# Two graph attention layers on eight cores: another order for TensorE, split guard sums, score rows by way of DRAM, and node rows loaded later

## The chip, the cores and the metric

The kernel runs on the 8 NeuronCores of one Trainium2 chip, four on each die. All cores run the same program on their own arrangement of the data and don't talk to each other: each computes the whole first layer for all 4096 nodes (its result is needed everywhere in the second) and the second layer for its own 512 nodes. A core has TensorE (PE in the rows; PEld are its weight loads), VectorE (DVE), ScalarE (ACT), GpSimd (POOL) and SyncE (SP), each with its own instruction stream, and 16 DMA engines that serve both DMA queues used here (POOL's for the edges, SP's for all else). The metric is the device time in microseconds of the slowest core.

## What is computed

For each layer, with `adj` a 4096 x 4096 matrix of 0 and 1:

```python
Wh, We = x @ W, entity @ W                       # layer 0; layer 1 has h @ W.T for both
scores = (Wh @ a1)[:, None] + (We @ a2)[None, :]
e = where(scores > 0, scores, 0.2 * scores)
e = where(adj > 0, e, NEG_BIG)
attention = softmax(e, axis=1)
x = layernorm(x + elu(attention @ entity + x))   # layer 0
x = layernorm(x + elu(attention @ Wh))           # layer 1
```

N = M = 4096 nodes and entities, 64 features, everything in float32 but the adjacency matrix, which the kernel takes as bf16.

## The kernel before

**Tiling.** The 4096 queries (rows of `adj`) are cut into G = 8 groups of B = 512, the 4096 keys into T = 32 tiles of 128. A step k is one tile of keys (on the partitions) against one group of queries (along the free dimension); n = k // 32 is the group and jt = k % 32 the tile. Groups 0 to 7 are layer 0, and the ninth (n = 8) is layer 1 for the core's own 512 queries; it is cut again into a first part of 24 tiles (called FIRST, SPLIT = 24) and a last of 8 (LAST). 288 steps in all.

**One step on four engines.** VectorE writes the score of the tile into one of BANKS = 5 PSUM banks (L863: the row `s_row` of the group's query scores, copied to all partitions, maximum with the key's column, minimum with the edges). TensorE adds a row `u_rows` to it, `fill` (L1230). ScalarE takes the exponential into one of 20 `probs` buffers, `exp_step` (L557). TensorE multiplies it with the values, `use` (L1248), and with ones for the denominator, `count` (L1261, four steps at a time). VectorE may write the score of step k when the exponential of step k - 5 is done; ScalarE waits for the fill, the fill for the score. TensorE's order is written out by hand. Up to n = 7 it goes in rounds of eight tiles: fills of three, `use` of four, what stands `beside`, fills of three, `count` of eight, what stands beside, fills of two, `use` of four. The ninth group goes in rounds of four tiles: fills of two, `use`, fills of two, `count`.

**What a group needs beside its steps.** For a softmax that can't overflow, each group needs a bound on its scores. `guard_sums(m)` (L1203) multiplies all 32 edge tiles of group m with `guard_weights`: 32 matmuls into the bank `sums` (or a bank `acc` if m - 1 is in LATE = (0, 1, 7)). ScalarE copies them out together with the denominators of the group before (`keep_sums`, L611), TensorE transposes them (`turn_sums`, L1221), and VectorE makes `u_wide` from them in `guard`, one step of it behind each score from tile 17 (24 in LATE groups) on. `spread_u` (L1327) makes the group's row `u_rows`. The row `s_row` of group n + 1 comes from `spread_s` (L1312: `nodes_T`, loaded by SP, times `query_weights`) at tile 16 or 24 of group n, and ScalarE's copy `keep_s` (L574). `guard(m)` also needs the queries' scores as columns, `s_col`: `other_queries` on VectorE (L725 product, L730 sum) makes them for groups 1 to 7, one instruction behind each of the tiles 5, 7, ... 21 of group 0, from the node rows `x`. `turn` (L1282, for group 7 and the ninth L1285) transposes a group's result. GpSimd then computes `attend`, `normalise` and `make_keys` for groups 0 to 6; VectorE does it for group 7 in `last_results`, two of its steps behind each tile from 9 on of the ninth group, since the ninth group's last tiles are the keys that group 7 gives.

**DMA.** POOL loads the edges of each group in four chunks of 1 MB into three slots; group g + 3 goes where group g was. SP loads weights, entities (`values`), `nodes_T`, and the node rows `x` in two pieces: 4 tiles at the start, the other 28 when the third edge chunk of group 0 is in.

## Time and profile before

| | |
|---|---|
| time, median of 3 runs | 357.64 us (356.17 to 358.4) |
| profiled execution, its own time | 359.4 us |
| its span (slowest core, core 6) | 357.3 us |
| spans of the 8 cores | 352.8 to 357.3 us |
| TensorE busy | 308.4 us (86%), 1938 matmuls |
| VectorE busy | 281.7 us (79%), 541 instructions |
| ScalarE busy | 210.2 us (59%) |
| GpSimd busy | 173.5 us (49%) |
| POOL's DMA queue | 33.56 MB, 57.2% of 16 engines |
| SP's DMA queue | 3.38 MB, 3.6% of 16 engines |
| chain that ended last | PE 50%, DVE 21%, DMA 12%, issue 11% |

The span runs from the first to the last instruction; the time of an execution has a little around it. Times inside the trace count from the start of the span. The start, until about 44 us, waits for the first edges; then come nine groups of some 31 to 33 us; the last 17 us finish layer 1. The idle time in front of an instruction stands in brackets, with the engine and instruction whose end ended it.

### The profile page before, as it was taken

What the parts mean: (1) busy time and instruction counts of PE and PEld (TensorE: products, weight loads), DVE (VectorE), ACT (ScalarE), POOL (GpSimd) and SP (SyncE); (2) the same over time, 40 slices, a digit from 0 to 9 for tenths busy, and PEclk for the clock granted to TensorE, in tenths of its full rate; (3) what the DMA queues carried; (4) which work ended last, traced back from release to release, by engine and by line L of the source; (5) the groups of instructions that cost most, each with busy time, mean ns of one, the idle gap of its engine ahead of it and who ended that gap; (6) DMA issues with size and microseconds to landing.
All of it is one profiled execution on the core that took longest, in us unless ns stands there. A gap on an engine that the chain in (4) does not pass through costs nothing.

```text
span 357.3 us, 5581 instructions; the slowest of 8 cores (352.8 to 357.3 us)
## 1 busy us (share of the span) xinstructions
PE 308.4 (86%) x1938; PEld 90.1 (25%) x1938; DVE 281.7 (79%) x541; ACT 210.2 (59%) x369; POOL 173.5 (49%) x250
## 2 busy tenths in 40 slices
PE   3251489599999999999999999999999998998990
PEld 2010122033232322222232222222222322422340
DVE  2781299078778789979988997998899899789815
ACT  0020166258767667767677686766767865676730
POOL 8860000011065546877576677746585685744001
PEclk9995569699999999999999999999999999999997
DMA  7999999999997998499599949940000000000000
GB/s 156 181 179 173 202 174 177 170 171 176 171 172 129 150 168 147 71 146 172 100 146 162 171 76 160 159 89 3 0 0 3 0 2 1 2 0 0 3 0 15
DMA packets 5995, 37.28 MB, mean 104 GB/s; under 512 B 720, under 2 KB 1104, under 8 KB 1744
## 3 DMA queue, kind: packets, MB, share of 16 engines
q0 software_dynamic: 4608, 33.56, 57.2%
q1 hardware_dynamic: 1360, 3.38, 3.6%
q8 instruction: 15, 0.25, 0.3%
q14 instruction: 12, 0.10, 0.1%
HBM read 70.35 MB, written 0.13 MB: 197 GB/s over the span
## 4 chain that ended last, share of the span: by engine, by line
PE 50%; DVE 21%; DMA 12%; issue 11%; POOL 2%; ACT 2%; another core or an unknown queue 1%; POOLq 0%; DVEq 0%; ACTq 0%
PE acc L1248 24%; DVE score L863 14%; PE sums L1261 11%; DMA edges<-in_adj_dram 8%; PE score L1230 7%; DMA x<-in_nodes_dram 4%; PE sums L1203 3%; PE acc L1221 2%; PE acc L1203 1%; ACT probs L557 1%; PE acc L1282 1%; DVE u_wide L840 1%; DVE heights L825 1%; PE acc L1312 1%
## 5 line engine op out<-in xcount | busy, mean ns | idle before, releaser
L863 DVE SCALAR_TENSOR_TENSOR score<-s_row,nd_col,edges 128x512 f32<-128x512 f32 x288 | 222.4, 817 | 33.3 <-ACT probs L557 30.3
L557 ACT ACTIVATE probs<-score,d_col 128x512 f32<-128x512 f32 x288 | 180.8, 689 | 84.6 <-PE score L1230 84.5
L1248 PE MATMUL acc<-probs,values 128*64 128x512 f32 x576 | 141.7, 611 | 0.0
L1261 PE MATMUL sums<-probs,den_ones 128*9 128x512 f32 x576 | 71.0, 606 | 0.0
L1230 PE MATMUL score<-u_rows,ones_b 32*128 32x512 bf16 x288 | 51.9, 393 | 7.4 <-DVE score L863 6.0
L1248 PEld LDWEIGHTS acc<-probs,values 128*64 128x64 f32 x576 | 35.3, 137 | 59.1 <-issue 46.9
L359 POOL DMA_DIRECT2D edges<-in_adj_dram x32 | 17.9, 569 | 56.2 <-DVE score L863 55.4
L1230 PEld LDWEIGHTS score<-u_rows,ones_b 32*128 32x128 bf16 x288 | 12.9, 91 | 86.2 <-DVE score L863 53.9
L1203 PE MATMUL sums<-edges,guard_weights 128*8 128x512 bf16 x192 | 13.2, 413 | 12.1 <-DMA edges<-in_adj_dram 11.5
L411 POOL TENSOR_TENSOR tmp_a<-value_sum,dens 128x256 f32<-128x256 f32 x7 | 6.9, 981 | 29.7 <-DVE dens L891 16.1
L1261 PEld LDWEIGHTS sums<-probs,den_ones 128*9 128x9 f32 x576 | 12.0, 91 | 30.0 <-issue 29.9
L502 POOL TENSOR_TENSOR last_stats<-last_stats,half_neg 128x4 f32<-128x4 f32 x2 | 2.6, 1280 | 30.6 <-DVE last_stats L1061 25.8
L611 ACT COPY sums_sb<-sums 128x512 f32<-128x512 f32 x11 | 6.6, 600 | 18.2 <-PE sums L1203 15.3
L1312 PE MATMUL acc<-nodes_T_sb,query_weights 64*128 64x512 f32 x16 | 9.9, 701 | 7.0 <-DMA nodes_T_sb<-in_nodes_T_dram 7.0
L425 POOL TENSOR_SCALAR tmp_a<-tmp_a 128x256 f32<-128x256 f32 x7 | 4.5, 649 | 23.1 <-ACT tmp_a L615 23.1
L791 DVE TENSOR_REDUCE found<-acc 128x32 f32<-128x128 f32 x10 | 2.8, 280 | 15.6 <-PE acc L1221 15.6
L574 ACT ACT_TABLE_LOAD x1 | 1.3, 1283 | 20.4 <-DVE shift L765 20.4
L583 ACT CAST u_rows<-acc 128x512 bf16<-128x512 f32 x10 | 5.9, 586 | 10.1 <-PE acc L1327 10.1
L438 POOL TENSOR_TENSOR stats<-stats,half_neg 128x4 f32<-128x4 f32 x7 | 10.0, 1430 | 0.6
L1203 PE MATMUL acc<-edges,guard_weights 128*8 128x512 bf16 x96 | 6.5, 398 | 4.3 <-DMA edges<-in_adj_dram 4.3
L1221 PE MATMUL acc<-ident,sums_sb 128*128 128x128 f32 x48 | 8.5, 303 | 0.8 <-ACT sums_sb L611 0.7
L461 POOL TENSOR_SCALAR nd_col<-d_col,shift 128x4 f32<-128x4 f32 x7 | 4.1, 584 | 10.4 <-DVE d_col L1072 10.4
(204 smaller groups left out, 288.4 us busy)
## 6 DMA issues: line engine op xcount, KB each, us to landing
edges<-in_adj_dram POOLq DMA_DIRECT2D x32, 1024.0 KB, 26.0
values<-in_entities_dram SPq DMA_DIRECT2D x1, 1024.0 KB, 7.7
nodes_T_sb<-in_nodes_T_dram SPq DMA_DIRECT2D x8, 128.0 KB, 9.7
x<-in_nodes_dram SPq DMA_DIRECT2D x1, 896.0 KB, 14.8
x<-in_nodes_dram SPq DMA_DIRECT2D x1, 128.0 KB, 18.8
out_dram<-values SPq DMA_DIRECT2D x1, 128.0 KB, 1.8
w_sb<-n_weights_of_layers_dram SPq DMA_DIRECT2D x1, 98.0 KB, 2.0
```

Of the source, the lines that this page charges most:

```text
L359: pool.dma_start(edges[:, g % SLOTS, c * CT:(c + 1) * CT, :], adj[g, c]).then_inc(chunk_in[g % SLOTS][c], 16)
L411: mine(pool.tensor_tensor(tmp_a[:, :, :], over(value_sum[:, 0, :], GT), wide(dens[:, 0, :]), ALU.mult))
L438: mine(pool.tensor_tensor(stats[:, 1, :], stats[:, 3, :], half_neg[:, :], ALU.pow))
L557: nc.scalar.activation(probs[:, k % PROBS, :], score[k % BANKS][:, :], ACT.Exp, bias=d_col[:, layer_of(n), jt:jt + 1], scale=BIG).then_inc ...
L611: nc.scalar.copy(sums_sb[:, :, :], by_tile(rows[:, :])).then_inc(sums_kept, 1)
L863: dve.scalar_tensor_tensor(out=score[k % BANKS][:, :], in0=s_row[:, n % 2, :], scalar=nd8_col[:, layer_of(n), jt:jt + 1], in1=edges[:, edg ...
L1203: last = pe.matmul(guard_bank(m)[q * QUAD:q * QUAD + WINDOWS, :], guard_weights[:, min(part, 1), jt, :], edges[:, edge_slot(n), jt, :], st ...
L1221: last = pe.transpose(by_tile(sums_out(c)[:, :])[:, t, :], sums_sb[:, t, :], ident[:, :])
L1230: pe.matmul(score[k % BANKS][:, :], ones_b[r:r + QUAD, :], u_rows[r:r + QUAD, m % 2, :], start=False, stop=True, skip_group_check=True).th ...
L1248: ins = pe.matmul(acc[m % 2][h:h + HALF, :], values[layer_of(n)][:, jt, :], probs[:, k % PROBS, :], start=k < first_step(m) + 2, stop=k >= ...
L1261: last = pe.matmul(sums[q * QUAD:q * QUAD + WINDOWS + 1, :], den_ones[:, :], probs[:, (b * QUADS + q) % PROBS, :], start=b * QUADS == firs ...
L1312: pe.matmul(row_bank(n)[:, :], query_weights[h:h + HALF, :], nodes_T_sb[h:h + HALF, :], start=True, stop=True).then_inc(rows_spread, 1)
```

## The change

Four things change.

**The last group's first 24 tiles in rounds of eight.** TensorE takes them as in the groups before: fills of three, use, fills of three, count of eight, fills of two, use. The last eight tiles stay in rounds of four. What stood at a tile of this group moves to the round that holds it.

**Guard sums in two pieces.** In groups 2 to 6 the 32 matmuls of the next group's guard become 16 at tile 4 and 16 behind the following `use`.

**Score rows through DRAM.** For groups 3 to 7 (NEAR = 3) the row of query scores is no longer computed by TensorE from `nodes_T`. VectorE makes `far_col`, the 20 tiles of `s_col` scaled and shifted, TensorE transposes it in one matmul at tile 0 of group 2 (`turn_far_rows`), ScalarE copies the 20 x 128 result (`keep_far_rows`), SP writes it to DRAM and loads each group's row from there to all 128 partitions, once group n - 2 no longer needs the buffer.

**Nodes loaded later.** SP loads `x` in three pieces: 4 tiles at the start, 8 when the last chunk of group 0 is in, and 20 when the last chunk of group 1 is in. `nodes_T` of group 1 moves behind the first of these waits, that of group 2 behind the second. `other_queries` follows: the first eight tiles behind tiles 9, 12 and 15 of group 0, the others behind tiles 10 to 22 of group 1, with the offsets after each part.

The core of the diff:

```diff
-    OTHERS_AT = (5, 7, 9, 11, 13, 15, 17, 19, 21)
+    OTHERS_AT = (9, 12, 15, T + 10, T + 12, T + 13, T + 14, T + 16, T + 17, T + 18, T + 20, T + 21, T + 22)
+    NEAR = 3
+    TURN_ROWS_AT, KEEP_ROWS_AT = 0, 2
...
-            load_nodes_T(1)
-
-            sp.wait_ge(chunk_in[0][CHUNKS - 2], 16)
-            sp.dma_start(x[:, GT:T, :], nodes[:, GT:T, :]).then_inc(nodes_in, 16)
-            for g in range(2, G):
-                sp.wait_ge(rows_spread, s_use(g - 2) + 1)
-                load_nodes_T(g)
+
+            sp.wait_ge(chunk_in[0][CHUNKS - 1], 16)
+            sp.dma_start(x[:, GT:NEAR * GT, :], nodes[:, GT:NEAR * GT, :]).then_inc(nodes_in, 16)
+            load_nodes_T(1)
+            sp.wait_ge(rows_spread, s_use(0) + 1)
+            sp.wait_ge(chunk_in[1][CHUNKS - 1], 16)
+            load_nodes_T(2)
+            sp.dma_start(x[:, NEAR * GT:T, :], nodes[:, NEAR * GT:T, :]).then_inc(rest_nodes_in, 16)
+            sp.wait_ge(far_rows_kept, 1)
+            sp.dma_start(far_dram.rearrange("g (t p) -> (g t) p", p=P), far_rows[:, :]
+                         ).then_inc(far_rows_out, 16)
+            sp.wait_ge(far_rows_out, 16)
+            for n in range(NEAR, G):
+
+                sp.wait_ge(scored, first_step(n - 1))
+                sp.dma_start(s_row[:, n % 2, :], far_dram[n - NEAR:n - NEAR + 1, :].to_broadcast([P, B])
+                             ).then_inc(s_row_in[n % 2], 16)
...
+            def keep_far_rows():
+                act.wait_ge(far_rows_turned, 1)
+                nc.scalar.copy(far_rows[:, :], row_bank(NEAR - 1)[0:far_rows.shape[0], 0:P]
+                               ).then_inc(far_rows_kept, 1)
...
-                offsets(0, slice(GT, T))
+                    offsets(0, tiles)
+                    yield
+                dve.tensor_scalar(far_col[:, :], s_col[:, NEAR * GT:T], (1 - SLOPE) * UNIT,
+                                  shift[:, 0:1], ALU.mult, ALU.add).then_inc(far_cols_made, 1)
                 yield
...
                 if jt == 0:
-                    dve.wait_ge(rows_kept, s_use(n) + 1)
+                    if NEAR <= n < G:
+                        dve.wait_ge(s_row_in[n % 2], 16 * far_loads(n))
+                    else:
+                        dve.wait_ge(rows_kept, s_use(n) + 1)
...
+                here = tiles if half is None else tiles[0:T // 2] if half == 0 else tiles[T // 2:]
+                for jt in here:
...
+            def turn_far_rows():
+
+                pe.wait_ge(far_cols_made, 1)
+                pe.wait_ge(rows_kept, u_use(NEAR - 1) + 1)
+                pe.transpose(row_bank(NEAR - 1)[0:far_col.shape[1], 0:P], far_col[:, :], ident[:, :]
+                             ).then_inc(far_rows_turned, 1)
...
                     if n not in LATE:
-                        guard_sums(n + 1)
+                        guard_sums(n + 1, half=0)
...
                 use_quad(k)
-            for k in range(G * T, STEPS, QUADS):
+                if n > 0 and n not in LATE and jt == 0:
+                    guard_sums(n + 1, half=1)
+            for k in range(G * T, G * T + SPLIT, 2 * QUADS):
+                jt = k % T
+                fills(k, (0, 1, 2))
+                if jt == LAST_TURN_AT:
+                    turn_sums(guard_copy(LAST))
+                use_quad(k - QUADS)
+                fills(k, (3, 4, 5))
+                count_quad(k - 2 * QUADS)
+                count_quad(k - QUADS)
+                if jt == 0:
+                    turn(G - 1)
+                fills(k, (6, 7))
+                if jt == LAST_DEN_AT - QUADS:
+                    turn_den(G - 1)
+                if jt == SPLIT - 2 * QUADS:
+                    spread_u(LAST)
+                use_quad(k)
+                if jt == LAST_SUMS_AT - QUADS:
+                    guard_sums(LAST)
+            for k in range(G * T + SPLIT, STEPS, QUADS):
```

TensorE's instructions in group 3, from the transposes of group 2's result to those of the sums. Before:

```order
L1282 MATMUL acc<-ident,acc_sb 128x128 x4
L1203 MATMUL sums<-edges,guard_weights 8x512 x32
L1230 MATMUL score<-u_rows,ones_b 128x512 x2
L1248 MATMUL acc<-probs,values 64x512 x4
L1230 MATMUL score<-u_rows,ones_b 128x512 x3
L1248 MATMUL acc<-probs,values 64x512 x4
L1221 MATMUL acc<-ident,sums_sb 128x128 x4
```

And in the changed kernel (its lines 1326, 1243, 1271, 1292 and 1262 are the same operations):

```order
L1326 MATMUL acc<-ident,acc_sb 128x128 x4
L1243 MATMUL sums<-edges,guard_weights 8x512 x16
L1271 MATMUL score<-u_rows,ones_b 128x512 x2
L1292 MATMUL acc<-probs,values 64x512 x4
L1243 MATMUL sums<-edges,guard_weights 8x512 x16
L1271 MATMUL score<-u_rows,ones_b 128x512 x3
L1292 MATMUL acc<-probs,values 64x512 x4
L1262 MATMUL acc<-ident,sums_sb 128x128 x4
```

The second half of the guard sums has moved behind the fills of tiles 6 and 7 and the use of tiles 0 to 3. Later in the same group the row `L1312 MATMUL acc<-nodes_T_sb,query_weights 128x512`, before the fills of tiles 19 to 21, is gone.

TensorE in the ninth group, from the denominator transposes of group 7 (L1295, in the changed kernel L1339) to the transposes of LAST's guard sums. Before:

```order
L1295 MATMUL acc<-den_rows,sums_sb 128x1 x4
L1248 MATMUL acc<-probs,values 64x512 x4
L1230 MATMUL score<-u_rows,ones_b 128x512 x2
L1261 MATMUL sums<-probs,den_ones 9x512 x4
...
L1230 MATMUL score<-u_rows,ones_b 128x512 x2
L1248 MATMUL acc<-probs,values 64x512 x4
L1230 MATMUL score<-u_rows,ones_b 128x512 x2
L1261 MATMUL sums<-probs,den_ones 9x512 x4
L1203 MATMUL acc<-edges,guard_weights 8x512 x8
L1230 MATMUL score<-u_rows,ones_b 128x512 x2
L1221 MATMUL acc<-ident,sums_sb 128x128 x4
```

Changed:

```order
L1339 MATMUL acc<-den_rows,sums_sb 128x1 x4
L1292 MATMUL acc<-probs,values 64x512 x4
L1271 MATMUL score<-u_rows,ones_b 128x512 x3
L1292 MATMUL acc<-probs,values 64x512 x4
L1271 MATMUL score<-u_rows,ones_b 128x512 x3
L1305 MATMUL sums<-probs,den_ones 9x512 x8
L1271 MATMUL score<-u_rows,ones_b 128x512 x2
L1292 MATMUL acc<-probs,values 64x512 x4
L1243 MATMUL acc<-edges,guard_weights 8x512 x8
L1271 MATMUL score<-u_rows,ones_b 128x512 x3
L1262 MATMUL acc<-ident,sums_sb 128x128 x4
```

The fills of tiles 11 to 13 now stand together ahead of the first two counts of this group, and the third count, which stood ahead of the guard sums, stands behind them.

SP's queue with the semaphores that each row waits for. Before:

```order
L328 DMA x<-in_nodes_dram 128x256
L323 DMA nodes_T_sb<-in_nodes_T_dram 64x512
L332 DMA x<-in_nodes_dram 128x1792 [waits chunk_in0_2]
L323 DMA nodes_T_sb<-in_nodes_T_dram 64x512 [waits rows_spread] x6
```

Changed:

```order
L343 DMA x<-in_nodes_dram 128x256
L346 DMA x<-in_nodes_dram 128x512 [waits chunk_in0_3]
L338 DMA nodes_T_sb<-in_nodes_T_dram 64x512
L338 DMA nodes_T_sb<-in_nodes_T_dram 64x512 [waits chunk_in1_3,rows_spread]
L351 DMA x<-in_nodes_dram 128x1280
L353 DMA far_rows_dram<-far_rows 20x128 [waits far_rows_kept]
L359 DMA s_row<-far_rows_dram 128x512 [waits scored,far_rows_out]
L359 DMA s_row<-far_rows_dram 128x512 [waits scored] x4
```

Five loads of nodes_T have become one small write and five loads of rows, and two loads wait for later edge chunks than before.

## Rows read from the trace of the kernel before

**Rows 1.** Busy us (x count) per engine, clock, DMA share, GB/s; group 4

```profile
182.00:213.50 31.50, 31.08 (x211) 8.68 (x208) 28.62 (x49) 22.53 (x41) 21.96 (x27) 1.00 0.85 138
```

**Rows 2.** Chain that ended last (start us, us, what), core 6, at group 1's guard

```profile
62.35 4.28 another core or an unknown queue
```

**Rows 3.** Span and mean granted clock, the fastest core

```profile
core 0: 352.8 us, clock 0.949
```

**Rows 4.** TensorE's timeline (start us, us, instructions [idle before]) of core 0

```profile
63.12 0.60 PE L1203 MATMUL acc<-edges,guard_weights 128*8 128x512 bf16 x8 [1.79 <-DMA edges<-in_adj_dram]
82.70 0.66 PE L1282 MATMUL acc<-ident,acc_sb 128*128 128x128 f32 x4
```

**Rows 5.** The same timeline of core 6, turn(0)

```profile
87.14 0.66 PE L1282 MATMUL acc<-ident,acc_sb 128*128 128x128 f32 x4
```

**Rows 6.** Chain that ended last, group 4

```profile
188.86 0.59 PE acc L1221 x4
...
190.59 1.12 DVE score L863 x2
...
202.23 0.39 PE score L1230
```

**Rows 7.** TensorE's timeline, core 6, start of group 2, then group 4

```profile
116.36 0.87 PE L1230 MATMUL score<-u_rows,ones_b 32*128 32x512 bf16 x3
...
195.92 1.12 PE L1312 MATMUL acc<-nodes_T_sb,query_weights 64*128 64x512 f32 x2
...
202.23 0.39 PE L1230 MATMUL score<-u_rows,ones_b 32*128 32x512 bf16 x1 [0.42 <-DVE score L863]
```

**Rows 8.** SP's queue (packets, MB, engine share) in 31-37.3, 37.3-46 and 46-61 us

```profile
q1 hardware_dynamic: 30, 0.22, 11.7%
...
q1 hardware_dynamic: 128, 0.73, 30.8%
...
q1 hardware_dynamic: 66, 0.10, 2.9%
```

**Rows 9.** Busy times by stretch as in rows 1, around the wait for the chunk

```profile
60.00:66.70 6.70, 2.37 (x34) 0.59 (x32) 2.57 (x6) 0.70 (x2) 0.00 (x0) 0.90 1.00 160
...
65.00:66.00 1.00, 0.00 (x0) 0.00 (x0) 0.00 (x0) 0.00 (x0) 0.00 (x0) 0.65 0.91 147
```

**Rows 10.** Groups of instructions (count, busy us, mean ns, idle before): other_queries, parts of eight

```profile
L725 DVE TENSOR_TENSOR attended<-x,w_all 128x512 f32<-128x512 f32 x3 | 2.1, 688 | 0.1
L730 DVE TENSOR_REDUCE s_col<-attended 128x8 f32<-128x512 f32 x3 | 2.0, 680 | 0.0
```

**Rows 11.** VectorE's timeline, first scores of group 3

```profile
143.29 2.70 DVE L863 SCALAR_TENSOR_TENSOR score<-s_row,nd_col,edges 128x512 f32<-128x512 f32 x3 [0.20 <-ACT probs L557]
```

**Rows 12.** DMA from issue to landing: nodes_T (from its line), then x (page)

```profile
DMA to landing us min/median/max: 7.2/9.7/22.0
...
x<-in_nodes_dram SPq DMA_DIRECT2D x1, 896.0 KB, 14.8
```

**Rows 13.** TensorE's timeline: a count of sixteen in group 4, then the ninth group

```profile
189.70 1.91 PE L1261 MATMUL sums<-probs,den_ones 128*9 128x512 f32 x16
...
314.87 1.05 PE L1261 MATMUL sums<-probs,den_ones 128*9 128x512 f32 x8
...
323.14 0.39 PE L1230 MATMUL score<-u_rows,ones_b 32*128 32x512 bf16 x1 [0.75 <-DVE score L863]
```

**Rows 14.** VectorE's timeline, scores of tiles 12, 13 and 15 of the ninth group

```profile
317.45 0.75 DVE L863 SCALAR_TENSOR_TENSOR score<-s_row,nd_col,edges 128x512 f32<-128x512 f32 x1
...
318.58 0.75 DVE L863 SCALAR_TENSOR_TENSOR score<-s_row,nd_col,edges 128x512 f32<-128x512 f32 x1
...
322.33 0.75 DVE L863 SCALAR_TENSOR_TENSOR score<-s_row,nd_col,edges 128x512 f32<-128x512 f32 x1
```

**Rows 15.** VectorE's timeline, a guard instruction in groups 1 and 4

```profile
106.05 0.22 DVE L821 SCALAR_TENSOR_TENSOR heights<-heights,span,s_over 128x4 f32<-128x4 f32 x1
...
195.76 0.57 DVE L821 SCALAR_TENSOR_TENSOR heights<-heights,span,s_over 128x4 f32<-128x4 f32 x1
```

More of the change, by code:

```diff
@@ L1180, in _, with guard_sums @@
         def _(pe):
[L1181 removed]
+            def guard_sums(m, half=None):
                 n, part = min(m, G), part_of(m)
@@ L1206, in guard_sums @@
                                      start=jt < tiles[0] + QUADS, stop=jt > tiles[-1] - QUADS)
-                last.then_inc(guard_done, 1)
+                if here[-1] == tiles[-1]:
+                    last.then_inc(guard_done, 1)
             def turn_sums(c):
```

48 lines of the change are left out of this document (27 added, 21 removed).

## The prediction

> **What bounds the kernel now.** I read the busy times by group first: in the group from 182.0 to 213.5 us TensorE is busy 31.08 of 31.50 us and VectorE 28.62 [rows 1]. That looks like a TensorE bound, but busy shares don't say which wait ends last, so I read the chain of waits. Two places in it matter. At the start it runs through DMA: TensorE sums the first 24 tiles of group 1's guard, then stands from 62.35 us for 4.28 us until the last edge chunk of group 1 is in [rows 2]; the chain calls it an unknown queue, and core 0's timeline names the edges' DMA in front of the same eight matmuls [rows 4]. From there on the fast core and the slow one differ only by this: core 0 gets that chunk at 63.12 us and reaches turn(0) (TensorE's transposes of group 0's result, L1282) at 82.70, core 6 gets it at about 66.63 and reaches turn(0) at 87.14 [rows 2, 4, 5]; 4.4 us there, and 4.5 us in the spans, 352.8 against the page's 357.3 [rows 3]. So a microsecond at this landing is a microsecond of the end. In the middle the chain of each group has two parts. TensorE holds it from the fill of tile 26 to the transposes of the sums (188.86 us), ScalarE's exponential follows, and then VectorE holds it from 190.59 until TensorE's fill at 202.23 [rows 6]. In that fill TensorE has waited 0.42 us for VectorE's scores, and the score-row product L1312 (195.92 us) lies inside VectorE's part [rows 7].
>
> **Start: nodes loaded later.** Two transfers leave the time ahead of group 1's last chunk: the last 20 node tiles (128 x 1280 x 4 B = 0.655 MB) and nodes_T of group 2 (0.131 MB), 0.786 MB. SP's queue carried 0.22, 0.73 and 0.10 MB in three stretches of 6.3, 8.7 and 15 us, at 11.7, 30.8 and 2.9% of the engines' time: 0.74 + 2.68 + 0.44 = 3.86 us for 1.05 MB [rows 8]. For 0.786 MB that is 2.9 us. The other end: at the 160 GB/s that all engines moved from 60 to 66.7 us [rows 9], 0.786 MB is 4.9 us. I take 2.9, since it is the price of these very transfers. nodes_T(1) only moves behind the first group's last chunk and stays ahead of the second's; it changes the first start, not this landing.
>
> Does TensorE come in time? The first group's chunks come some 1.5 us sooner (0.74 us of the queue's time, and 0.13 MB of nodes_T(1) at 160 GB/s, 0.8 us). VectorE's three big products and sums of the others, 0.69 and 0.68 us each [rows 10], stood between the first scores; one pair moves from tiles 5 and 7 to 9 and 12, the rest into group 1. I count 0.9 us at the first eight tiles. TensorE so ends its 24 tiles at 62.4 - 2.4 = 60.0 us, the chunk comes at 66.6 - 2.9 = 63.7, and the landing still decides. The clock: core 6 was granted 1.00 until 65 us and 0.65 in the microsecond after [rows 9], so after some 3 us without work its clock fell from 2.4 to 1.2 GHz. Core 0, idle for 1.79 us, took 19.6 us from chunk to turn, core 6 20.5 [rows 2, 4, 5]: the fall costs 0.9 us. The idle time here becomes 3.7 us, so I leave it paid; the other end is 0.9 us won. **Term: -2.9 (from -2.9 to -5.8).**
>
> **Group 1 takes the node products.** VectorE gets two products and sums of eight tiles, one pair of four, and small ones, some 4 us, between tiles 10 and 22. I followed its order by hand against TensorE's: tile 18's score ends about 0.3 us after TensorE wants it, all others before. **Term: +0.3 (0 to 1).** The late node load is issued when the chunk lands, about 64 us; the whole of it before, 896 KB, took 14.8 us, so it is in by 79, and tile 42's product stands near 85.
>
> **Score rows through DRAM.** Removed: L1312 on TensorE (1.12 us [rows 7]) and ScalarE's copy, five times (groups 2 to 6, for the rows of 3 to 7). Added: one transpose and one copy of 20 x 128 in group 2, a 10 KB write, five loads of 256 KB on SP's queue. If TensorE were the bound all over, that would be 5 x 1.05 = 5.2 us. But L1312 is in VectorE's part of the group: TensorE comes 1.05 us sooner to tile 26 and waits 1.47 us in place of 0.42. VectorE's list of instructions is the same there, and none of its scores between 190.6 and 202.2 waits for ScalarE. **Term: 0 per group (0 to -1.05).** The transpose costs TensorE about 0.3 us where it partly waits for VectorE: **+0.2**. Arrival: the transpose stands ahead of the fills of tiles 3 to 5 of group 2, at 116.36 us [rows 7]; 0.3 us for it and some 1 for ScalarE's copy give 117.7, and VectorE takes group 3's first score at 143.29 [rows 11]; both shift alike, so write and load have 25.6 us together. The 128 KB loads of nodes_T landed in 7.2 to 22.0 us, median 9.7 [rows 12]; two medians are 19.4. The later loads have a whole group, 31 us, each. I cost them at nothing.
>
> **Guard sums in two pieces.** Same 32 matmuls. The fills of tiles 6 and 7 come 0.9 us sooner, but tile 11's fill, which releases VectorE's part through its exponential, still has both pieces ahead of it. The copy of the sums waits for the second piece: ScalarE is then 0.3 us later on tile 8, and the transposes of the sums, which come 1.9 us behind, don't notice. **Term: 0 (-0.2 to +0.3 per group).**
>
> **Last group in rounds of eight.** TensorE saves work. Two counts of eight matmuls take 2 x 1.05 us, one of sixteen 1.91 [rows 13], and one block of fills of 0.39 [rows 7] goes: 0.58 us per eight tiles by durations, some 0.44 once the overlap of neighbours (0.06 to 0.07 each) is off, three times 0.44 = 1.3 us. But VectorE works through last_results between tiles 9 and 16 of this group: its scores of tiles 12, 13 and 15 start only at 317.45, 318.58 and 322.33 us [rows 14], and TensorE already waits 0.75 us at tile 15 [rows 13]. What starts at 314.87 us is a count before [rows 13] and use(4) now; it takes 1.87 us, so TensorE asks for tiles 11 to 13 together at 316.7, and both counts stand behind the fill of tile 13. By hand: ScalarE has its exponential for the elu ready earlier, so VectorE comes some 0.6 us sooner to tile 12, and tile 13's score ends at 318.58 - 0.6 + 0.7 = 318.7. TensorE stands about 1.7 us, counts until 320.9, waits for tile 15 until 322.33 - 0.7 + 0.7 = 322.3, and has then a use of four tiles (1.87 us) before it which it had behind it at 323.14 before. That is 0.8 sooner and 1.9 more to do, less a block of fills. **Term: +0.8 (-0.7 to +1.8).**
>
> **Sum.** -2.9 + 0.3 + 0.2 + 0 + 0.8 = -1.6 us. The profiled span is 357.3 us, its own time 359.4, so 357.8; the median of the three runs is 357.64, and 356.0 is my number.
>
> **Rivals.**
> *TensorE is the bound after all.* For it: 31.08 busy of 31.50 [rows 1]. Against it: the chain through VectorE [rows 6]. All five groups give 1.05 us: 356.0 - 5.2 = 350.8. Chance 0.13.
> *The start gives all.* By bytes and with the clock kept the first term is -5.8: 356.0 - 2.9 = 353.1. For the bytes speaks that the engines are full all through; against them the queue's own share [rows 8]. The clock decides itself by whether the wait of core 6 comes near core 0's 1.79 us. Chance 0.20. The Trainium skill says in "TensorE: Matmul & The Clock Gate", on the warmup mystery, that the array's low clock is the default and recent activity releases it; by that rule a shorter pause keeps the clock, as core 0's row shows for its pause.
> *VectorE's part shortens.* L821 takes 0.57 us at 195.76, beside GpSimd's attend, and 0.22 at 106.05 [rows 15]; GpSimd's work for the keys moves 0.9 us forward with the split, and if attend also left VectorE's part, up to 0.7 us of each of four groups would go: 356.0 - 2.8 = 353.2. Against it: attend starts on the denominator of the same part. Chance 0.04. The Trainium skill, "SBUF — State Buffer", on who interferes with whom, calls the port pair of VectorE and GpSimd an exclusive lock that blocks the loser for a whole instruction; that fits these two rows.
> *The rows through DRAM come late* (slower). Place: group 3's first score. It decides at write plus load over 25.6 us, and costs over 1% from 30.7. With the slowest nodes_T (22.0) as the write and the 896 KB load (14.8) as the load: 36.8, 11.2 late, 367.2. Chance 0.07.
> *The last group loses more* and the start gives no more than 2.9: at +1.8 in the last group and +1 in group 1, 357.7. This is within 1%.
>
> **How the numbers follow.** 1% is 3.6 us, about what a measurement of this kernel can tell from no change. My forecast and its own spread (its terms' ends without the second rival: 356.0 - 1.5 - 0.3 - 0.2 - 0.8 = 353.2 and 356.0 + 1.0 + 0.7 + 1.2 = 358.9) has 0.56. Under 354.0 lie the first three rivals: faster 0.37. Over 361.2 lies the late row, and 0.01 of several losses together: slower 0.08. Same 0.55. The range goes from 350.8 (the first rival) to 358.9; outside it remain the late row and the cases in which the first two rivals meet, under 2 in 10. Mine alone: 353.2 to 358.9.
>
> **What would show it.** Start: the last edge chunk of group 1 near 63.7 us on the slowest core, turn(0) near 84.2. Middle: the period of groups 3 to 5 still 31.4 us, with TensorE idle 1.4 to 1.5 us at tile 26; a period near 30.4 would prove me wrong. No wait of VectorE for s_row. Last group: waits of TensorE for scores of tiles 13 and 15 of 1 to 2 us, and the part from turn(7), the first matmul of L1285, to the end no shorter than before. If it is shorter by over 0.7 us, my hand order of that group is wrong.

## The result, and the profile after

The changed kernel takes 355.51 us (median of 20 runs, 354.29 to 360.56) where the kernel before takes 356.89 (20 runs on the same chip). The ratio is 0.996, interval 0.9945 to 0.9975: 1.4 us less, within 1%. On another chip (e5 below) the same two kernels stood at 357.08 and 356.89 us, ratio 1.000 (0.9977 to 1.0023). One execution of the changed kernel and one each of e1, e4 and e10 fell in the chip's slower state (over 1.5% above the fastest of their kernel), and all ratios and mean spans below leave them out.

The profiled executions differ by more, 359.4 and 354.29 us in their own time, spans 357.3 and 352.2 us. The second is the fastest of its 20, the first is slower than all 20 of its kernel. So this pair can't be read as the effect. The page of the changed kernel, its slowest core, core 4:

```profile
PE 304.2 (86%) x1929; PEld 88.7 (25%) x1929; DVE 285.6 (81%) x548; ACT 208.5 (59%) x365; POOL 170.6 (48%) x250
PE 49%; DVE 24%; issue 12%; DMA 9%; ACT 2%; POOL 2%; another core or an unknown queue 1%; POOLq 0%; DVEq 0%; ACTq 0%
s_row<-far_rows_dram SPq DMA_DIRECT2D x5, 256.0 KB, 3.3
x<-in_nodes_dram SPq DMA_DIRECT2D x1, 640.0 KB, 18.7
```

TensorE is busy 4.2 us less and VectorE 3.9 us more; DMA has 9% of the chain in place of 12. The rows from DRAM land in 3.3 us by the median. What follows is better read by milestones. From turn(2) to turn(7) the eight cores of an execution agree to some 0.03 us; the other stretches spread where the text says so. "turn(0) to (1)" is the time between TensorE's transposes of the results of groups 0 and 1, at tile 4 of groups 1 and 2. Medians over the eight cores of one profiled execution each, us:

| | before | changed | e1 | e2 | e3 | e4 | e8 | e10 | e12 |
|---|---|---|---|---|---|---|---|---|---|
| group 1's last chunk used | 64.71 | 60.86 | 61.92 | 61.84 | 61.39 | 61.43 | 60.70 | 61.90 | 61.08 |
| from there to turn(0) | 19.58 | 17.94 | 18.67 | 17.94 | 17.94 | 17.94 | 17.94 | 17.94 | 17.94 |
| turn(0) to (1) | 31.86 | 32.54 | 32.54 | 32.49 | 32.48 | 32.55 | 32.54 | 32.55 | 32.54 |
| turn(1) to (2) | 31.57 | 31.86 | 31.87 | 33.30 | 31.86 | 32.45 | 31.86 | 30.98 | 30.98 |
| turn(2) to (3) | 31.43 | 31.32 | 31.32 | 31.43 | 31.32 | 31.42 | 31.32 | 30.98 | 31.57 |
| turn(3) to (4) | 31.43 | 31.33 | 31.32 | 31.42 | 31.32 | 31.43 | 31.32 | 30.98 | 31.57 |
| turn(4) to (5) | 31.72 | 31.62 | 31.62 | 31.72 | 31.61 | 31.72 | 31.62 | 31.33 | 31.92 |
| turn(5) to (6) | 32.03 | 32.20 | 32.20 | 32.04 | 32.20 | 32.04 | 32.04 | 32.04 | 32.10 |
| turn(6) to (7) | 33.15 | 33.16 | 33.15 | 33.15 | 33.16 | 33.15 | 33.15 | 33.14 | 33.15 |
| turn(7) to the end | 46.94 | 47.66 | 46.95 | 46.95 | 47.66 | 47.65 | 46.94 | 46.94 | 46.95 |

**The start.** TensorE's timeline of the changed kernel, core 0 and then core 4, the rows that answer to [rows 4, 5]:

```profile
59.20 0.60 PE L1243 MATMUL acc<-edges,guard_weights 128*8 128x512 bf16 x8 [0.21 <-DMA edges<-in_adj_dram]
77.14 0.66 PE L1326 MATMUL acc<-ident,acc_sb 128*128 128x128 f32 x4
...
60.88 0.60 PE L1243 MATMUL acc<-edges,guard_weights 128*8 128x512 bf16 x8 [1.87 <-DMA edges<-in_adj_dram]
80.47 0.65 PE L1326 MATMUL acc<-ident,acc_sb 128*128 128x128 f32 x4
```

The pauses are 0.2 to 1.9 us now, 1.8 to 4.3 before. From the chunk to turn(0) core 0 takes 17.94 us and core 4 19.59. Why they differ, the stretches of busy times say (columns as in [rows 1]; the last three are clock, DMA share, GB/s), core 4 and then core 0 of the changed kernel:

```profile
62.00:66.00 4.00, 4.00 (x22) 0.95 (x14) 0.84 (x2) 2.18 (x4) 0.00 (x0) 0.58 0.99 178
...
62.00:66.00 4.00, 4.00 (x21) 1.42 (x23) 3.31 (x11) 2.67 (x5) 0.00 (x0) 1.00 1.02 194
```

Core 4, which had stood 1.87 us, was granted 0.58 of the 2.4 GHz there (the lower of the two levels, 1.2 GHz, for most of it), core 0 all of it. The same view of the kernel before, core 0:

```profile
64.00:66.00 2.00, 2.00 (x15) 0.47 (x16) 0.76 (x1) 1.92 (x4) 0.00 (x0) 0.59 1.05 180
66.00:68.00 2.00, 2.00 (x12) 0.66 (x4) 0.00 (x0) 0.41 (x1) 0.00 (x0) 0.56 0.97 164
```

So core 0's clock had fallen before, too, after its 1.79 us. A fall costs 19.58 - 17.94 = 1.64 us here, and more (20.5 to 20.7 us for this stretch) after pauses over 3.6 us.

**The last group.** TensorE's waits in the changed kernel, core 4, answering to [rows 13]:

```profile
311.74 0.39 PE L1271 MATMUL score<-u_rows,ones_b 32*128 32x512 bf16 x1 [0.43 <-DVE score L902]
312.87 0.39 PE L1271 MATMUL score<-u_rows,ones_b 32*128 32x512 bf16 x1 [0.75 <-DVE score L902]
316.62 0.39 PE L1271 MATMUL score<-u_rows,ones_b 32*128 32x512 bf16 x1 [1.21 <-DVE score L902]
323.61 0.39 PE L1271 MATMUL score<-u_rows,ones_b 32*128 32x512 bf16 x1 [0.67 <-DVE score L902]
```

They stand at tiles 12, 13, 15 and 21, and seven cores take 47.64 to 47.68 us from turn(7) to the end, 0.72 more than before. Core 6 takes 49.63. Its busy times beside core 4's:

```profile
310.00:320.00 10.00, 9.15 (x42) 2.02 (x42) 6.66 (x15) 5.59 (x15) 5.30 (x6) 0.66 0.00 0
...
310.00:320.00 10.00, 7.61 (x46) 1.68 (x42) 8.72 (x22) 6.20 (x19) 4.63 (x6) 1.00 0.00 0
```

Here too a clock fell, in the waits that the rounds of eight bring. It fell behind waits of 0.37 and 0.75 us at tiles 12 and 13, stayed low for some 8 us, and cost 2.0 us. Over the six kernels with these rounds that I profiled the clock fell in this group on 14 of 48 cores. On seven it stayed low for 7 to 8 us, at 2.0 us; on the other seven for some 4 us, which cost them 0.2 us at most.

### The profile page after: what moved, and what is told of

Its sections match the earlier page's. It is cut to its first block, busy times and chain, and to the rows that moved or that the text cites. A ratio compares the mean times of both kernels' runs of the same rounds, so it can differ in the third digit from the quotient of the medians.

```text
span 352.2 us, 5561 instructions; the slowest of 8 cores (348.8 to 352.2 us)
## 1 busy us (share of the span) xinstructions
PE 304.2 (86%) x1929; PEld 88.7 (25%) x1929; DVE 285.6 (81%) x548; ACT 208.5 (59%) x365; POOL 170.6 (48%) x250
## 4 chain that ended last, share of the span: by engine, by line
PE 49%; DVE 24%; issue 12%; DMA 9%; ACT 2%; POOL 2%; another core or an unknown queue 1%; POOLq 0%; DVEq 0%; ACTq 0%
PE acc L1292 23%; DVE score L902 15%; PE sums L1305 10%; DMA edges<-in_adj_dram 9%; PE score L1271 7%; PE sums L1243 3%; ACT probs L582 2%; PE acc L1262 2%; DVE u_wide L876 1%; PE acc L1326 1%; DVE u_whole L868 1%; DVE heights L861 1%; PE acc L1378 1%; DVE heights L857 1%; PE acc L1356 1%
## 5 line engine op out<-in xcount | busy, mean ns | idle before, releaser
L902 DVE SCALAR_TENSOR_TENSOR score<-s_row,nd_col,edges 128x512 f32<-128x512 f32 x288 | 224.8, 827 | 25.5 <-ACT probs L582 22.9
L1271 PE MATMUL score<-u_rows,ones_b 32*128 32x512 bf16 x288 | 53.6, 391 | 11.3 <-DVE score L902 10.7
L1243 PE MATMUL sums<-edges,guard_weights 128*8 128x512 bf16 x192 | 14.1, 414 | 9.7 <-DMA edges<-in_adj_dram 9.2
L1356 PE MATMUL acc<-nodes_T_sb,query_weights 64*128 64x512 f32 x6 | 4.3, 801 | 6.7 <-DMA nodes_T_sb<-in_nodes_T_dram 6.7
L1243 PEld LDWEIGHTS sums<-edges,guard_weights 128*8 128x8 bf16 x192 | 3.6, 86 | 20.1 <-DMA edges<-in_adj_dram 10.8
L444 POOL TENSOR_TENSOR tmp_b<-tmp_b,tmp_a 128x256 f32<-128x256 f32 x7 | 8.3, 1187 | 0.5
## 6 DMA issues: line engine op xcount, KB each, us to landing
nodes_T_sb<-in_nodes_T_dram SPq DMA_DIRECT2D x3, 128.0 KB, 12.4
```

Source lines behind the costliest of these rows:

```text
L444: pool.tensor_tensor(tmp_b[:, :, :], tmp_b[:, :, :], tmp_a[:, :, :], ALU.add).then_inc(neg_made, 1)
L902: dve.scalar_tensor_tensor(out=score[k % BANKS][:, :], in0=s_row[:, n % 2, :], scalar=nd8_col[:, layer_of(n), jt:jt + 1], in1=edges[:, edg ...
L1243: last = pe.matmul(guard_bank(m)[q * QUAD:q * QUAD + WINDOWS, :], guard_weights[:, min(part, 1), jt, :], edges[:, edge_slot(n), jt, :], st ...
L1271: pe.matmul(score[k % BANKS][:, :], ones_b[r:r + QUAD, :], u_rows[r:r + QUAD, m % 2, :], start=False, stop=True, skip_group_check=True).th ...
L1356: pe.matmul(row_bank(n)[:, :], query_weights[h:h + HALF, :], nodes_T_sb[h:h + HALF, :], start=True, stop=True).then_inc(rows_spread, 1)
```

## The experiments

The time is that of the slowest of eight cores, and the two falls of the clock come on some cores and not on others. So beside the ratio I give the mean span of all cores over the runs, and its difference to the kernel before in the same series (whose own mean went from 353.1 to 354.4 between series).

| | ratio to before (interval) | mean core span, difference |
|---|---|---|
| e1 last group in fours | 0.9906 (0.9878 to 0.9934) | -3.05 |
| e2 start alone | 0.9958 (0.9939 to 0.9976) | -1.66 |
| e3 rows by TensorE | 0.9954 (0.9937 to 0.9972) | -2.13 |
| e4 guard sums whole | 0.9931 (0.9903 to 0.9958) | -2.08 |
| e5 changed kernel | 1.0000 (0.9977 to 1.0023) | -0.84 |
| e6 before, TensorE kept busy | 0.9950 (0.9932 to 0.9969) | -1.13 |
| e7 VectorE more | 0.9984 (0.9962 to 1.0007) | -1.30 |
| e8 candidate | 0.9871 (0.9850 to 0.9893) | -3.28 |
| e9 denominators at 22 | 0.9873 (0.9838 to 0.9909) | -4.19 |
| e10 denominators at 21 | 0.9823 (0.9786 to 0.9859) | -5.32 |
| e11 eights alone | 1.0029 (1.0007 to 1.0050) | +1.12 |
| e12 e10, VectorE more | 0.9932 (0.9901 to 0.9963) | -3.26 |

**e1.** The changed kernel with the ninth group's loop of before.

```diff
-            for k in range(G * T, G * T + SPLIT, 2 * QUADS):
+            for k in range(G * T, STEPS, QUADS):
                 jt = k % T
-                fills(k, (0, 1, 2))
+                fills(k, (0, 1))
...
```

> The changed kernel with the ninth group's 24 first tiles back in rounds of four. My theory: these rounds cost TensorE waits at tiles 12 to 15 that are longer than the counts saved; from turn(7) to the end the changed kernel took 47.6 us and the one before 46.9. Expected: that stretch back to 46.9, 0.7 us less than the changed kernel, so a ratio to the kernel before of 0.994 where the changed kernel has 0.996. Rival: the rounds of eight do save TensorE's 1.3 us and the 0.7 us came from something that reached this stretch from elsewhere (the later turn of group 7); then this kernel is as slow as the changed one there or up to 0.6 us slower.

From turn(7) to the end all eight cores took 46.94 to 46.97 us. The theory holds for this stretch. The ratio fell further than 0.994; that the cores with 2 us more at the end are gone as well goes the same way, but the changed kernel did not run in this series, so how much of the ratio this is stays open.

**e2.** The kernel before with the changed loads and `other_queries`, nothing else.

```diff
-            sp.wait_ge(chunk_in[0][CHUNKS - 2], 16)
-            sp.dma_start(x[:, GT:T, :], nodes[:, GT:T, :]).then_inc(nodes_in, 16)
+            sp.wait_ge(chunk_in[0][CHUNKS - 1], 16)
+            sp.dma_start(x[:, GT:NEAR * GT, :], nodes[:, GT:NEAR * GT, :]).then_inc(nodes_in, 16)
+            load_nodes_T(1)
...
```

> The kernel before with one part of the change alone: the nodes loaded later and their products spread over groups 0 and 1. My theory: all that the change wins is here; the last edge chunk of group 1 lands 3.9 to 4.4 us sooner and turn(0) comes 5 to 6 us sooner than in the kernel before on every core, group 1 takes 0.3 to 0.6 us longer, all later stretches are as before. Expected: 4 to 5 us less than the kernel before in the same profile terms, ratio 0.987 to 0.990. Rival: the gain of the start is real only in one execution and is mostly given back later (TensorE or VectorE waits in groups 1 and 2, or the edges of later groups land later): then the ratio is 0.996 or above, like the changed kernel's, and the span from turn(0) to the end is 2 us or more longer than before.

The rival was right: 1.8 us by medians. The start does come 4.7 us sooner (turn(0) at 79.77 on average, 84.51 in the profile of before), but from turn(0) to the end it is 273.2 us on average in place of 270.1. The loss stands in group 2. TensorE's timeline, core 5:

```profile
113.68 1.47 PE L1230 MATMUL sums<-edges,guard_weights 128*8 128x512 bf16 x24
117.91 0.60 PE L1230 MATMUL sums<-edges,guard_weights 128*8 128x512 bf16 x8 [2.76 <-DMA edges<-in_adj_dram]
```

And its busy times behind that wait (columns as above):

```profile
119.00:123.00 4.00, 4.00 (x13) 0.78 (x11) 1.75 (x3) 2.70 (x6) 1.20 (x4) 0.57 1.04 170
```

Group 3's guard is summed at tile 4 of group 2; its last edge chunk is not in. It is the wait of group 1 over again, 55 us later: a TensorE that is 4 us ahead meets the edges there, and turn(1) to turn(2) takes 31.81 to 36.28 us. The clock has a part in this too. On five cores (waits of 0.41 to 1.90 us) it stayed, and the stretch is 31.4 us and the wait. On three (waits of 1.89, 2.55 and 2.76 us) it fell, to a mean of 0.57 in the row above, and the stretch is some 2.1 us longer still. In the changed kernel the second sixteen stand behind a `use`, and wait for nothing (core 4):

```profile
113.59 1.04 PE L1243 MATMUL sums<-edges,guard_weights 128*8 128x512 bf16 x16
116.75 1.04 PE L1243 MATMUL sums<-edges,guard_weights 128*8 128x512 bf16 x16
```

**e3.** The changed kernel with `spread_s` and the `nodes_T` loads for groups 3 to 7 again, and no `far_rows`.

```diff
-                if n < NEAR - 1 and jt == due(S_AT, n):
+                if n < G - 1 and jt == due(S_AT, n):
                     spread_s(n + 1)
-                if n == NEAR - 1 and jt == TURN_ROWS_AT:
-                    turn_far_rows()
```

> The changed kernel with the score rows of groups 3 to 7 made by TensorE's product again, as before, all else changed. My theory: the product L1312 lies in VectorE's part of each group, so its return costs next to nothing: periods of groups 3 to 5 31.4 us in place of 31.33, group 2 and 1 together 0.3 us shorter as the transposed rows are gone, total within 0.3 us of the changed kernel. Rival, TensorE is the bound all over: 5 products of 1.05 us, 5.2 us slower than the changed kernel, period 32.4. Rival, the loads through DRAM disturb: this kernel is faster than the changed one by over 0.5 us.

From turn(0) on every median agrees with the changed kernel's within 0.06 us, so the rows through DRAM are worth nothing in this kernel, and the rival of a TensorE bound falls. TensorE's timelines in group 3 show where the 1.05 us go, first e3 and then the changed kernel (e5), both core 1; turn(2) is at 143.44 and 143.26 us there:

```profile
157.47 1.12 PE L1340 MATMUL acc<-nodes_T_sb,query_weights 64*128 64x512 f32 x2
158.52 0.39 PE L1258 MATMUL score<-u_rows,ones_b 32*128 32x512 bf16 x3
...
163.54 0.39 PE L1258 MATMUL score<-u_rows,ones_b 32*128 32x512 bf16 x1 [0.29 <-DVE score L889]
```

```profile
157.29 0.39 PE L1271 MATMUL score<-u_rows,ones_b 32*128 32x512 bf16 x3
...
160.05 0.39 PE L1271 MATMUL score<-u_rows,ones_b 32*128 32x512 bf16 x1 [0.21 <-DVE score L902]
...
163.38 0.38 PE L1271 MATMUL score<-u_rows,ones_b 32*128 32x512 bf16 x1 [0.42 <-DVE score L902]
```

The fills of tiles 19 to 21 come 14.03 us after turn(2) without the product and 15.08 with it; the fill of tile 26 comes after 20.12 and 20.10. VectorE's score is what both wait for.

**e4.** The changed kernel with the guard sums of groups 3 to 7 whole.

```diff
-                        guard_sums(n + 1, half=0)
+                        guard_sums(n + 1)
...
-                if n > 0 and n not in LATE and jt == 0:
-                    guard_sums(n + 1, half=1)
```

> The changed kernel with the 32 guard matmuls of groups 3 to 7 in one piece again. My theory: the split moves no wait that ends last, so nothing changes: within 0.3 us, periods of groups 3 to 5 31.3 to 31.5 us. In group 6, where I measured 0.2 us more after the change, 0.2 us may come back. Rival: the split is what shortened these groups by 0.1 us each or what put GpSimd's attention beside VectorE's small operations; then periods move by 0.3 us or more each, 1.5 us in all, to either side.

Three effects of the split, none of which I had: it takes 0.1 us off each of turn(2) to turn(5), adds 0.17 before turn(6), and, the large one, it covers most of the lateness of group 3's edges: whole sums took 31.54 to 33.73 us in group 2, split ones 31.86 or 31.87 on 30 of the 32 cores of the changed kernel, e3, e5 and e7. The other two took 31.98 and 32.31; the latter waited 0.28 us for the edges within its second half. On the core with 31.54 no edge was waited for, so the split itself costs 0.3 us in that group.

**e5.** The changed kernel once more, in the series of e6 to e8.

> The changed kernel itself, so that its eight cores can be set beside those of the runs that undo a part. By milestones of the profiled cores I expect a mean core span of 352.0 to 352.5 us against 354.4 of the kernel before: start -3.1 by the landing and -1.4 by a clock that does not fall on most cores, +0.6 in group 1, +0.3 in group 2, -0.1 in each of groups 3 to 5, +0.2 in group 6, +0.95 in the last group (47.7 in place of 46.95 on most cores and 2 us more on about one in eight). Ratio 0.993 to 0.996. Rival: the landing of the last edge chunk of group 1 lies at 60.6 us on average, as in the first profile, and not at 61.6 as in the four experiments; then the mean is 351 and the ratio 0.991.

The milestones came as in the first profile; the ratio did not, it is 1.000. The mean core is 0.84 us faster, the slowest of eight not at all: in the profile four cores had the fall at the start, and two of these, cores 0 and 2, at the end as well (49.8 and 49.7 us). Core 0 was the slowest with 354.5 us, core 1, with neither, had 350.5.

**e6.** The kernel before with twelve matmuls that add zeros.

```diff
+                    if m == 1 and jt == T - CT:
+                        pe.wait_ge(zero_made, 1)
+                        for _ in range(12):
+                            pe.matmul(guard_bank(m)[0:WINDOWS, :], zero_b[:, :],
+                                      edges[:, edge_slot(n), 0, :], start=False, stop=False)
                     if jt % CT == 0:
                         pe.wait_ge(chunk_in[edge_slot(n)][jt // CT], edges_come(n))
```

> The kernel before with twelve more matmuls (weights of zero, 8 columns, over 512 columns of edges already there, so they add nothing) on TensorE ahead of its wait for the last edge chunk of group 1. They fill some 2.6 us of the 1.8 to 4.3 us in which it stood. My theory: the pause halves the granted clock on every core of the kernel before, which costs 1.65 us between the chunk and turn(0) (19.58 in place of 17.94 us). Expected: the landing where it was, chunk to turn(0) 17.94 us on at least six cores, spans 1.6 us shorter on average, ratio 0.995 to 0.996. Rival: the 1.65 us comes from VectorE's shorter list ahead of turn(0) in the changed kernel and not from the clock; then this stretch stays at 19.5 us and the ratio is 1.000.

```profile
61.24 2.75 PE L1206 MATMUL acc<-edges,zero_b 128*8 128x512 bf16 x12
64.83 0.60 PE L1211 MATMUL acc<-edges,guard_weights 128*8 128x512 bf16 x8 [0.84 <-DMA edges<-in_adj_dram]
82.78 0.66 PE L1290 MATMUL acc<-ident,acc_sb 128*128 128x128 f32 x4
```

That is core 0: 17.95 us from chunk to turn(0), and 17.93 to 18.14 on all eight, with the chunk used at 64.25 us on average (64.70 before). The granted clock, 0.56 from 66 to 68 us on core 0 before, is 1.00 here (clock, DMA share and GB/s last, as above):

```profile
66.00:68.00 2.00, 2.00 (x20) 0.64 (x12) 0.76 (x1) 2.00 (x4) 0.00 (x0) 1.00 1.06 193
```

So the clock, not VectorE's list, is what costs 1.64 us. The mean core gained 1.13 us, less than this, as not every core loses its clock in every execution of the kernel before (e11 shows one such).

Group 2 was 0.34 us shorter too (31.23). Its traces tell where: some 9 us behind turn(1), VectorE's score waits 0.76 us in e6 (1.13 before) and starts 8.60 us behind turn(1) (8.97 before), while GpSimd's `key_sum` beside it takes 0.65 us (0.32 before). It is so on all eight cores of each. The two engines go in the other order there; what turned it isn't shown.

**e7.** The changed kernel with one more VectorE instruction in groups 3 to 6.

```diff
+                if NEAR <= n < G - 1 and jt == 22:
+                    dve.tensor_reduce(spare[:, :], x[:, 0:8, :], AX.X, ALU.add)
```

> The changed kernel with one more reduction on VectorE (128 x 512 to 128 x 8, some 0.68 us, its result is not used) at tile 22 of groups 3 to 6. My theory: VectorE's part, tiles 14 to 26, holds each group, so it costs its whole length each time: periods of groups 3 to 5 32.0 in place of 31.33 us, 2.7 us more in all than the changed kernel. Rival: since TensorE is busy 31.1 of 31.4 us it is the bound, and VectorE has slack: then the periods move by under 0.2 us and the total by under 0.8 us.

It cost nothing in groups 3 to 5 (31.32, 31.32, 31.61) and 0.2 us before turn(6). With e3 that left a group that neither 1.05 us of TensorE nor 0.67 us of VectorE lengthens. VectorE's timelines resolve it, e5 and then e7, both core 5 in group 3:

```profile
157.77 0.75 DVE L902 SCALAR_TENSOR_TENSOR score<-s_row,nd_col,edges 128x512 f32<-128x512 f32 x1
158.43 0.69 DVE L861 SCALAR_TENSOR_TENSOR heights<-heights 128x4 f32<-128x4 f32 x1
159.04 1.30 DVE L902 SCALAR_TENSOR_TENSOR score<-s_row,nd_col,edges 128x512 f32<-128x512 f32 x1
160.26 0.57 DVE L868 SCALAR_TENSOR_TENSOR u_whole<-heights,s_rest 128x4 f32<-128x4 f32 x1
```

```profile
158.32 0.67 DVE L1192 TENSOR_REDUCE spare<-x 128x8 f32<-128x512 f32 x1
158.92 0.14 DVE L862 SCALAR_TENSOR_TENSOR heights<-heights 128x4 f32<-128x4 f32 x1
```

The operation behind the added one fell from 0.69 to 0.14 us. GpSimd's timeline of e5 says what it had stood for:

```profile
157.91 1.19 POOL L438 TENSOR_TENSOR tmp_a<-tmp_a,x 128x256 f32<-128x256 f32 x1
159.06 0.72 POOL L441 TENSOR_TENSOR tmp_b<-attended 128x256 f32<-128x256 f32 x1
159.87 0.94 POOL L443 TENSOR_TENSOR tmp_b<-tmp_b,dens 128x256 f32<-128x256 f32 x1
```

VectorE's small operation ends at 159.12, as GpSimd's of 157.91 does (159.10); the next one, 0.57 us from 160.26, ends at 160.83, GpSimd's at 160.81. The added reduction, which reads one input, took its 0.67 us beside GpSimd as it did away from it (0.68 in e12). The Trainium skill ("SBUF — State Buffer", who interferes with whom) says that a VectorE instruction with two inputs in SBUF contends with a GpSimd instruction that reads SBUF, for ports that it calls an exclusive lock, and that a reduction doesn't on this chip; the trace agrees in both.

**e8.** The changed kernel with e1's loop, the guard sums of group 7 whole, and six of e6's matmuls.

```diff
-                        guard_sums(n + 1, half=0)
+                        guard_sums(n + 1, half=0 if n < G - 2 else None)
...
+                        for _ in range(6):
```

> The changed kernel with the ninth group in rounds of four, the guard sums of group 7 in one piece again (they lie in group 6), and six of the zero matmuls ahead of the wait for group 1's last chunk. Expected against the changed kernel: -0.75 us in the ninth group and no core with 2 us more there, -0.17 in group 6 (32.03 in place of 32.20), and chunk to turn(0) 17.94 us on all cores where one to four of eight had 19.5. A mean core span of 350.7 to 351.1 us where last_fours alone had 351.3, slowest core 352 us, ratio to the kernel before 0.988 to 0.990. Rival: the six matmuls delay the cores on which the chunk was already there, and by more than the clock gives: then chunk starts lie 0.5 us later and the mean span is that of e1_last_fours or above.

352.62 us against 356.89. Each term came as expected, and the mean over the cores was 349.8 us, 0.9 lower than the low end of what I expected, with the slowest core of a run only 0.7 us above that mean (2.7 in e5): much of the gain is that no core falls behind.

**e9 and e10.** e8 with the denominators of groups 1 to 4 taken later, at tile 22 and at tile 21.

```diff
-                if jt >= DEN_AT:
+                if jt >= (DEN_AT if n < 2 or n >= G - 2 else 21):
```

> e8_candidate with one number changed: VectorE takes the denominators (four small operations) of groups 1 to 4 at tiles 22 to 25 of groups 2 to 5, not 17 to 20. GpSimd's attention starts on them, so it starts some 4 us later and no longer beside VectorE's small guard operations. In e7_vector_more 0.67 us more work on VectorE cost nothing, since the small operation behind it fell from 0.69 to 0.14 us: VectorE stands there until an instruction of GpSimd ends. My new theory: this standing holds the groups, VectorE's part shortens by the excess of four small operations and one score (0.43 + 0.55 + 0.55 + 0.43 + 0.5 us), and TensorE, freed of the product, can use up to the 0.63 us that it waits in a group. Expected: periods of groups 3 to 5 30.7 to 31.0 in place of 31.32, 1.3 to 2.5 us less than e8_candidate over four groups. Rival: TensorE's own order holds the group and its 0.63 us of waits come back elsewhere: within 0.3 us. Second rival: GpSimd's later attention makes ScalarE or VectorE wait at tile 28 or in the next group, and the periods grow.

> As e9_den_later with tiles 21 to 24. GpSimd's first instruction then begins beside VectorE's last small guard operation (tile 24). By my theory one excess of 0.55 us is left where TensorE waits for it: periods of groups 3 to 5 between e9's and 31.32 us. Rival: the start of the attention matters for what lies behind it and not for this; then e10 is as fast as e9 or faster by up to 0.3 us per group.

e10 is the fastest kernel of all, 351.74 us against 358.16, 1.4 to 2.1% less by its interval: turn(1) to turn(2) 30.98 in place of 31.86, then 30.98, 30.98 and 31.33 in place of 31.32, 31.32 and 31.62, 1.85 us in all. VectorE's small operations in group 3 of e10, core 4, none next to GpSimd any more:

```profile
157.73 0.16 DVE L863 SCALAR_TENSOR_TENSOR heights<-heights 128x4 f32<-128x4 f32 x1
...
158.54 0.16 DVE L870 SCALAR_TENSOR_TENSOR u_whole<-heights,s_rest 128x4 f32<-128x4 f32 x1
...
159.45 0.20 DVE L878 TENSOR_TENSOR u_wide<-u_whole,u_wide 128x16 bf16<-128x16 f32 x1
```

e9, one tile later, missed: 31.22 us, behind e10, where I had expected it ahead. My second rival was at work, as ScalarE's and VectorE's timelines (core 0) show:

```profile
165.90 0.42 ACT L647 ACTIVATE tmp_a<-tmp_b 128x256 f32<-128x256 f32 x1 [0.55 <-POOL tmp_b L446]
...
169.78 0.42 DVE L1113 TENSOR_REDUCE stats<-values 128x4 f32<-128x256 f32 x1 [0.61 <-POOL values L453]
```

In e8 GpSimd stood 3.75 us for that exponential; e10 uses this slack up to its end, and e9 goes past it.

**e11.** The kernel before with rounds of eight in the ninth group.

> The kernel before with one part of the change alone: the ninth group's first 24 tiles in rounds of eight. My theory: from turn(7) to the end 47.65 us in place of 46.95 on most cores, and 49.7 on one or two of eight, where the waits at tiles 12 to 15 halve TensorE's clock for a time; mean span 0.9 us above the kernel before, and the slowest core 1 to 1.5 us above it, ratio 1.002 to 1.005. Rival: the 2 us more on some cores comes with the changed start (a different moment at which the ninth group begins); then no core has it here, and the ratio is 1.002.

Six cores took 47.58 to 47.67 us to the end, two 49.68 and 49.74; the mean span rose by 1.12 us. Of the 48 cores profiled with these rounds 7 had the 2 us; of the 64 with fours none had, and none had a fall of the clock there. The rival, that it takes the changed start, falls. Here seven cores of the kernel's old start kept their clock through pauses of 1.7 to 2.4 us.

**e12.** e10 with e7's reduction.

> e10_den21 with the unused reduction of e7_vector_more on VectorE (128 x 512 to 128 x 8, 0.67 us) at tile 22 of groups 3 to 6. In e7 it cost nothing in groups 3 to 5 (31.32 us) and 0.2 in group 6. My theory: it was hidden there in the time in which VectorE stood for GpSimd; e10 has no such time left and TensorE waits only 0.51 us in a group. Expected: the reduction stands beside no shortened operation, and the periods of groups 3 and 4 grow by 0.3 to 0.67 us, 1 to 2 us over the groups against e10_den21. Rival: the period is TensorE's own order of 30.47 busy us and VectorE has slack everywhere; then it costs nothing again, and the gain of e10 comes from somewhere else than VectorE's time.

Now it costs 0.59 us in each of groups 3 to 5 (31.57, 31.57, 31.92) and 0.05 before turn(6), the reduction is 0.68 us long and nothing behind it shrinks. So VectorE's part holds the group, as the chain said [rows 6], and in e7 the reduction was hidden in time that VectorE stood for GpSimd.

## Why the prediction was right, and where its steps failed

356.0 was forecast and 355.5 measured, -1.6 us against -1.4. The total is nearer than its terms, and that is in part luck: a fall at the start that mostly didn't come made up for what group 1, the split and the falls in the last group cost beyond my terms. In e5's series the same pair of kernels gives +0.2 us.

**Start, -2.9: the landing was right.** Over the kernels profiled with the new start the chunk is used at 60.6 to 61.8 us on average, with the old one at 64.3 to 64.7: 3.2 us, near my 2.9 and far from the 4.9 by bytes. The places that I named in the changed kernel's own trace weren't met: on the slowest core I had the chunk near 63.7 us and turn(0) near 84.2, and the latest were 61.20 and 80.47.

**The step on the clock failed.** "Core 0, idle for 1.79 us, took 19.6 us from chunk to turn, core 6 20.5: the fall costs 0.9": I had looked at core 6's clock only. Core 0's had fallen as well, so 19.6 was no price of a kept clock, nor does its row show that a pause of 1.79 us keeps the clock; the stretch with a kept clock is 17.94, and the fall costs 1.64. I also had 3.7 us of pause left and paid the fall; core 4 was left with 1.87 us and seven cores with less, since TensorE came to the wait 2.2 us sooner on average (2.4 forecast) and the landing 4.1 us in that execution. How often a kept clock comes on top is open: the old start lost it on all eight cores of the first profile and on one of eight in e11. The profiled pair differs by 5.1 us because core 6 of the kernel before had the latest chunk of all, 66.68 us, against 60.88 on core 4 after: in that pair my rival "the start gives all" came true, in the medians it did not. The Trainium skill ("TensorE: Matmul & The Clock Gate", the warmup mystery) has the low clock as the default that recent activity lifts; e6's rows agree, with 1.00 granted behind twelve matmuls of zeros where 0.56 was granted behind a pause.

**Group 1, +0.3: mis-sized.** It measured +0.68 (32.54), inside my 0 to 1.

**"Far transpose +0.2": the size was near and the cause wrong.** Group 2 is 0.3 us longer with the transposed rows and without them (e3); it is the split that costs it (e4).

**Rows through DRAM, 0: right (e3),** but not "TensorE waits 1.47 us in place of 0.42" at tile 26. It waits 0.21 us at tile 23, 0.42 at tile 26, and the 0.73 us of the two fills between hold another wait.

**"Guard sums in two pieces: 0": this step failed in what it left out.** I priced the split by its own delays and never asked what an earlier TensorE would meet next. Without it the start's gain is partly given back for group 3's edges (e2, e4): turn(1) to turn(2) is 33.30 us in e2 by the median, where the changed kernel has 31.86 and the kernel before 31.57. And with it group 2 loses 0.3 us and group 6 0.17, where my term was 0 with up to 0.3 allowed per group.

**Last group, +0.8: right on most cores,** +0.72, with waits of 0.43, 0.75 and 1.21 us at tiles 12, 13 and 15 where I had 1.7 and 1.4 in two. What failed is that I took the waits at their length: on 14 of 48 cores the clock fell in them as well, on half of these at 2.0 us more, and the slowest core sets the time.

**"VectorE's part shortens", chance 0.04.** The change did not bring it, but the mechanism is real: e10 gets 1.85 us from it, with one number. I held it against the rival that the attention starts on the denominators "of the same part"; that they need not be taken there I did not ask.

## What to carry to other kernels

When a wait for data is shortened, look for the next transfer that the earlier engine will meet, and keep the work that can stand behind something else movable there. A probe that costs nothing doesn't prove slack: look whether the operation behind it got shorter, as the engine may have been standing for a neighbour's port. Where the slowest of eight cores counts, a pause of TensorE of some 2 us can cost more than its length, since it takes the clock from some cores (1.64 us at the start here); filling it with matmuls of zeros took 2.0 us off the kernel before (356.89 to 354.87), and 1.1 us off its mean core.

## What the runs showed of the hardware

After which pause TensorE's clock falls isn't told by its length alone. In the wait for group 1's last chunk no core's clock fell after 1.78 us or less, and all did but one from 2.18 us on (that one had stood 2.42); between 1.79 and 2.14 us eight fell and nine kept it. In group 2's wait for edges (e2, e4) it fell after 1.89, 2.55 and 2.76 us and stayed after 1.90, 1.90 and 2.32. In the last group it fell on some cores behind waits of 0.4 and 0.75 us, little over 1 us apart. Where VectorE's small operations with two inputs met GpSimd's, one stood until the other's instruction was over: operations on 128 x 4 or 128 x 16 elements took up to 0.75 us beside GpSimd and 0.15 to 0.23 alone. 256 KB read from one 2 KB row of DRAM, written by the same kernel, landed in 3.3 us by the median of five (the first, beside more traffic, in 12.7), where 128 KB of `nodes_T` took 12.4 (median of three) in the busier start.

Still open: what turned the order of VectorE and GpSimd in group 2 of e6, why the split costs 0.3 us there, how the clock decides at pauses of the same length, and whether the rows through DRAM are worth something beside e10. They leave the bank free in which the denominators now wait longer; the product in its old place would write there, so e10 without them was not tried.
